# First normalisation on one engine, and constant products on both sides of a barrier

### What does this kernel compute?

```python
x = x + _L0_conv_ref(_gn(x), w_in, w_qk, w_out, rel_bias)   # x: (4, 64, 64, 1024)
x = x + _L1_conv_ref(_gn(x), W, b, threshold)

def _gn(v, G=32, eps=1e-5):              # 32 groups along the last axis of 1024
    g = v.reshape(B_, H_, W_, G, C_ // G)
    m = jnp.mean(g, axis=(1, 2, 4), keepdims=True)
    s = jnp.var(g, axis=(1, 2, 4), keepdims=True)
    return ((g - m) / jnp.sqrt(s + eps)).reshape(v.shape)

def _L0_conv_ref(x, w_in, w_qk, w_out, rel_bias):
    xr = jnp.einsum('bcft,hc->bhft', x, w_in).reshape(B, h * f, T)   # 8 heads, f = 64
    v = xr.reshape(B, h, f, T).transpose(0, 1, 3, 2)
    qk = jnp.einsum('bct,dc->bdt', xr, w_qk)             # then split into q and k
    sim = (jnp.einsum('bhnd,bhmd->bhnm', q, k) + bias) * f ** -0.5
    out = jnp.einsum('bhnm,bhmd->bhnd', softmax(sim), v).transpose(0, 1, 3, 2)
    return jnp.einsum('bhft,ch->bcft', out, w_out)

def _L1_conv_ref(coeffs, W, b, threshold):
    gated = coeffs * sigmoid(jnp.einsum('bcnd,ed->bcne', coeffs, W) + b)
    return jnp.where(jnp.abs(gated) < threshold, 0.0, gated)
```

### Which lines change?

All eight rows are normalised by VectorE. ScalarE's three scalings and GpSimd's three additions go, and the waits on them turn into waits on the eighth row. Of TensorE's six constant products behind the barrier three stay; four more run ahead of it, so there are seven in all.

```diff
--- before.py
+++ after.py
@@ -60,8 +60,6 @@
 PIECES = UNITS + 1
 SW = 32 + 2 * NH
 SQBUFS = 8
-DVE_NORM = (0, 1, 2, 4, 5)
-POOL_NORM = (3, 6, 7)
 PE_SQ = tuple(n for n in range(NT) if n % 8 in (1, 4, 6) or n == NT - 1)
 DVE_SQ = tuple(n for n in range(NT) if n not in PE_SQ)
 QT = T // TG
@@ -291,7 +289,6 @@
         tr_rdy, tr_read = sem("mixed_transposed"), sem("mixed_transposed_read")
         mom_rdy, gm_rdy, var_rdy, root_rdy = (sem(n) for n in ("moments", "group_means", "variance", "root"))
         off_rdy = sem("offsets_ready")
-        xs_act, xn_pool = sem("xr_scaled"), sem("xr_normalised_pool")
         xn_dve, xt_bank, xh_rdy, xlo_rdy = (sem(n) for n in ("xr_normalised", "xr_transposed", "xr_head", "xr_rest"))
         kc_ld = sem("krow_loaded")
         init_v = sem("ones_columns")
@@ -614,15 +611,13 @@
                 mm = pe.matmul(ps[GROUP * g:GROUP * (g + 1), 2, 0:2 * TB].rearrange("p (s k) -> p s k", s=2),
                                ones[:, 0:GROUP], by_tile[:, g], start=True, stop=True)
             mm.then_inc(gm_rdy, 1)
+            idle_products(bank(0), 4)
             end_phase(pe, 1)
-            idle_products(bank(0), 6)
+            idle_products(bank(0), 3)
 
             for half in range(2):
                 for q in range(TB // 2):
-                    if 4 * half + q in DVE_NORM:
-                        pe.wait_ge(xn_dve, DVE_NORM.index(4 * half + q) + 1)
-                    else:
-                        pe.wait_ge(xn_pool, POOL_NORM.index(4 * half + q) + 1)
+                    pe.wait_ge(xn_dve, 4 * half + q + 1)
                     for k in range(CB):
                         mm = pe.transpose(bank(CB * half + k)[:, q * P:(q + 1) * P],
                                           xrT[:, 4 * half + q, k * P:(k + 1) * P], ident)
@@ -931,10 +926,6 @@
 
             act.wait_ge(wqk_ld[1], 16)
             wqk_head(1)
-            act.wait_ge(off_rdy, 1)
-            for k in POOL_NORM:
-                nc.scalar.activation(xrT[:, k, :], xrT[:, k, :], ACT.Identity, bias=zero[:, 0:1],
-                                     scale=rstd[:, k:k + 1]).then_inc(xs_act, 1)
             act.wait_ge(late_ld, 32)
             nc.scalar.activation(QA[0][MROW:KROWS, :], basemask[MROW:KROWS, :], ACT.Identity, bias=basec[MROW:KROWS, 0:1],
                                  scale=basea[MROW:KROWS, 0:1]).then_inc(base_rdy, 1)
@@ -963,8 +954,7 @@
             def v_head(h):
 
                 if h == 1:
-                    act.wait_ge(xn_dve, len(DVE_NORM))
-                    act.wait_ge(xn_pool, len(POOL_NORM))
+                    act.wait_ge(xn_dve, TB)
                     act.wait_ge(v_hi, 1)
                 else:
                     act.wait_ge(pv_done, h * TB - TB)
@@ -1126,11 +1116,6 @@
             for s in range(2):
                 mset = nc.gpsimd.memset(V[s][:, :, VW - 1:VW], 1.0)
             mset.then_inc(init_v, 1)
-            pool.wait_ge(off_rdy, 1)
-            for i, k in enumerate(POOL_NORM):
-                row = xrT[:, k, :].rearrange("p (f h) -> p f h", h=NH)
-                pool.wait_ge(xs_act, i + 1)
-                nc.gpsimd.tensor_tensor(row, row, off[:, k, :].unsqueeze(1).to_broadcast((P, NF, NH)), ALU.add).then_inc(xn_pool, 1)
             def wqk_rest(h):
 
                 cols = slice(h * P, (h + 1) * P)
@@ -1138,8 +1123,7 @@
                 nc.gpsimd.tensor_tensor(wqkL[:, :, cols], wqk_in[:, :, cols], wqkH[:, :, cols], ALU.subtract).then_inc(wq_pool, 1)
 
             wqk_rest(1)
-            pool.wait_ge(xn_dve, len(DVE_NORM))
-            pool.wait_ge(xn_pool, len(POOL_NORM))
+            pool.wait_ge(xn_dve, TB)
             alone(pool)
             nc.gpsimd.tensor_copy(V[0][:, :, VHI:VHI + NF], of_head(0)).then_inc(v_hi, 1)
             v_rest(0)
@@ -1279,7 +1263,7 @@
             nc.vector.tensor_tensor(off[:, :, :], nmr[:, :].unsqueeze(2).to_broadcast((P, TB, NH)),
                                     wsum[:, 0:NH].unsqueeze(1).to_broadcast((P, TB, NH)), ALU.mult).then_inc(off_rdy, 1)
             dve.wait_ge(off_rdy, 1)
-            for k in DVE_NORM:
+            for k in range(TB):
                 row = xrT[:, k, :].rearrange("p (f h) -> p f h", h=NH)
                 nc.vector.scalar_tensor_tensor(out=row, in0=row, scalar=rstd[:, k:k + 1],
                                                in1=off[:, k, :].unsqueeze(1).to_broadcast((P, NF, NH)),
```

### What did one profiled run look like?

One profiled execution on the slowest core, in us unless ns is written; L12 is line 12 of the kernel. 1 busy time (PEld: TensorE's weight loads), 2 busy tenths in 40 slices (PEclk: granted clock), 3 DMA queues, 4 the chain that ended last, 5 costly groups with the idle time before them and its releaser, 6 DMA issues.

```text
span 492.3 us, 9751 instructions; the slowest of 8 cores (487.2 to 492.3 us)
## 1 busy us (share of the span) xinstructions
PE 457.2 (93%) x3928; PEld 248.0 (50%) x3928; DVE 368.1 (75%) x542; ACT 313.8 (64%) x452; POOL 189.6 (39%) x143
## 2 busy tenths in 40 slices
PE   0799879899999999999999998999999999999995
PEld 0244336456565656565666556444444444444444
DVE  1497857999898989898989997756666666665234
ACT  2559856979798989878888887753343433433222
POOL 0000026525171818172736681224453544545222
PEclk9889988989999999999999999999999999999998
DMA  7999937000505131332111260031111111111111
GB/s 205 328 340 328 303 131 105 28 9 1 162 15 121 57 101 76 62 115 51 41 34 49 103 239 4 1 81 59 43 65 44 43 65 43 65 43 65 64 44 64
DMA packets 22844, 46.74 MB, mean 95 GB/s; under 512 B 8768, under 2 KB 11328, under 8 KB 21776
## 3 DMA queue, kind: packets, MB, share of 16 engines
q1 hardware_dynamic: 22800, 46.13, 30.5%
HBM read 34.93 MB, written 8.42 MB: 88 GB/s over the span
## 4 chain that ended last, share of the span: by engine, by line
PE 70%; DVE 17%; ACT 5%; DMA 4%; issue 2%; POOL 0%; SPq 0%; DVEq 0%; ACTq 0%; POOLq 0%
PE ps L881 25%; PE ps L643 7%; DVE mxp L1314 5%; DVE area L1331 4%; PE ps L672 4%; PE ps L593 4%; PE ps L712 3%; PE ps L713 3%; PE ps L598 3%; PE ps L580 3%; PE ps L736 2%; PE ps L738 2%; DMA xT<-x 2%; DVE xrT L1505 2%; PE ps L744 2%
## 5 line engine op out<-in xcount | busy, mean ns | idle before, releaser
L881 PE MATMUL ps<-area,WH 128*128 128x512 f16 (+1 forms) x496 | 143.3, 372 | 1.1 <-POOL area L1158 1.1
L881 PE MATMUL ps<-area,WL 128*128 128x512 f16 (+1 forms) x248 | 92.2, 372 | 0.0
L1086 POOL TENSOR_TENSOR area<-area 128x1024 f16<-128x1024 f32 x25 | 54.3, 2172 | 84.6 <-ACT area L998 79.2
L1314 DVE TENSOR_REDUCE mxp<-ps 128x1 f32<-128x512 f32 x128 | 80.0, 677 | 2.1 <-PE ps L676 1.4
L998 ACT ACTIVATE area<-area 128x1024 f16<-128x1024 f32 x64 | 67.7, 1057 | 12.7 <-PE ps L744 11.3
L881 PEld LDWEIGHTS ps<-area,WH 128*128 128x128 f16 x496 | 48.3, 98 | 51.7 <-POOL area L1158 1.6
L993 ACT ACTIVATE area<-ps 128x512 f32<-128x512 f32 x128 | 69.1, 588 | 7.0 <-PE ps L717 4.9
L1171 POOL TENSOR_TENSOR yT<-xrT,xT 128x512 f32<-128x512 f32 (+1 forms) x32 | 40.4, 1264 | 75.1 <-DVE xrT L1507 75.1
L1331 DVE TENSOR_TENSOR area<-area 128x1024 f16<-128x1024 f32 x39 | 58.4, 1501 | 9.8 <-ACT area L998 9.6
L1505 DVE TENSOR_TENSOR xrT<-area,yT 128x512 f32<-128x512 f32 (+1 forms) x33 | 45.3, 1371 | 23.3 <-ACT yT L1060 20.0
L1039 ACT ACTIVATE area<-xT,nmr,rstd 128x512 f32<-128x512 f32 x32 | 26.0, 816 | 39.3 <-DVE xT L1466 39.0
(11 more groups left out here) (183 smaller groups left out, 793.1 us busy)
## 6 DMA issues: line engine op xcount, KB each, us to landing
xT<-x SPq DMA_DIRECT2D x16, 1024.0 KB, 15.2
xT<-x_own SPq DMA_DIRECT2D x8, 1024.0 KB, 7.1
out<-yT SPq DMA_DIRECT2D x31, 256.0 KB, 2.4
xT<-W SPq DMA_DIRECT2D x8, 512.0 KB, 5.0
WL<-w_qk SPq DMA_DIRECT2D x1, 1792.0 KB, 22.8
area<-bias_vectors SPq DMA_DIRECT2D x16, 96.0 KB, 3.3
area<-area SPq DMA_DIRECT2D x24, 64.0 KB, 2.2
area<-bias_vectors SPq DMA_DIRECT2D x16, 48.0 KB, 6.3
```

The costliest lines, as they stand in the source:

```text
L881: mm = pe.matmul(bank(n % 4)[:, 0:z - a], wp[:, k, e * P:(e + 1) * P], gp[s][:, k, a:z], start=(k == 0 and l == 0), stop=(k == TB - 1 and ...
L1086: nc.gpsimd.tensor_tensor(Plo[j % 2], P32[j % 2], Phi[j % 2], ALU.subtract).then_inc(lo_pool, 1)
L1314: nc.vector.tensor_reduce(mxp[:, i, half:half + 1], MB, AX.X, ALU.max).then_inc(m_free, 1)
```

### How fast was the old version?

| | before |
|---|---|
| median of 3 runs | 493.42 us (491.6 to 510.07) |
| profiled execution, its own time | 494.26 us |
| profiled span, slowest core (core 1) | 492.3 us |
| spans of the 8 cores | 487.2 to 492.3 us |
| busy: TensorE, VectorE, ScalarE, GpSimd | 93%, 75%, 64%, 39% |
| chain that ended last: TensorE, VectorE | 70%, 17% |

### Did it help?

The edit hardly moved the run time (-0.41%).

| | before | after |
|---|---|---|
| ratio, after to before | | 0.9959 (95%: 0.9942 to 0.9977) |
| that ratio of 493.6 us | | -2.0 us (-2.9 to -1.1) |
| profiled execution, its own time | 494.26 us | 491.28 us |
| profiled span, slowest core (core 1) | 492.3 us | 489.5 us |
| spans of the 8 cores | 487.2 to 492.3 us | 486.3 to 489.5 us |

The medians over all executions (493.62 us before, 507.81 us after, 20 each) can't be compared, because 8 of the 20 before and 12 of the 20 after had a die at a lower clock; the ratio is of the undisturbed ones.

The account below looks back on a forecast made before the run. TensorE's constants behind the barrier were the bound, VectorE's rows afterwards. Rows ending at 79.0 us put the projection at 79.65 instead of 81.2 us; 1.2 of that 1.5 us carried through gave 492.2 us, 8 in 10 between 490.0 and 494.6.

Parts of the forecast that it names:

- the rows: VectorE behind the first barrier: seven short rows and one long take 7.3 us, against 6.70 us for five before.
- what is carried to the end: From first projection to kernel end: of 1.5 us gained at the projection, 1.2 us reaches the end.
- what bounds the stretch, on core 1: Behind the first barrier: TensorE's twelve constant matmuls (6.98 us) delay the transposes before; VectorE's rows set the time after.
- the barrier comes 0.4 us later: First barrier: four products ahead end near 70.85 us, delaying it some 0.4 us; rows begin at 71.7 us.
- The four products: TensorE ahead of the barrier: four constant products at full clock take 2.6 us, about 0.32 us a matmul.
- the forecast of the projection: First projection, after transposes and VectorE's first rest: starts about 79.65 us, 1.5 us before 81.2 us.
- what each half is worth: Rows' move and products' move: one joint sum, 1.2 us gain; rows alone go from 6.70 to 7.3 us.
- the way to the other side: Ahead of the barrier: clock falls despite filling, four products take 4.6 us, barrier 2.2 us late, kernel 494.2 us; no separate chance.

### Why the prediction came true, and which of its steps did not

The time was forecast at 492.2 us, 1.2 us under before, and measured at 0.9959 (0.9942 to 0.9977) of before, which is 2.0 us less. The direction and the range held; several terms did not, and the two largest misses, on the rows and on what is carried to the end, both made the gain too small. The range was 4.6 us wide and would have held twice the forecast gain or none.

**The main cause.** TensorE's constant products held up the transposes behind the barrier, and they did so at half clock. Before, TensorE idled about 2.5 us ahead of the barrier, and on six of eight cores the granted clock fell from 1.00 to 0.50, the 1.2 GHz level; on core 1 the twelve matmuls of constants then took 6.98 us, against 4.11 us on a core where it stayed. With four products put ahead of the barrier and all six kept behind it, rows untouched, the clock stayed at 1.00. The stretch, which is the time from the last moments product (the last real matmul ahead of the barrier) to the first projection, fell from 11.9 us on the mean core (13.1 on the slowest) to 10.9 us on every core; the kernel took 0.9969 (0.9948 to 0.9991) of before. The clock by itself accounts for this down to 11.4 us, where the split rows stop the transposes, as on the two cores of before whose clock did not fall. The last half microsecond goes with TensorE, and no longer VectorE, being the last to reach the barrier: VectorE's five rows then took 5.72 us in place of 6.72 us. The whole change made it 10.8 us. The eight rows moved to VectorE alone, with the constants left as they were, gave 12.2 us and a ratio of 0.9996 (0.9974 to 1.0018): nothing. The Trainium skill, "TensorE: Matmul & The Clock Gate", section "What's actually happening", says that this clock is passed or gated by how busy TensorE has been lately. The traces agree: with TensorE idle ahead of the barrier the clock fell on 28 of 32 cores in four kernels, and with products there on none of 32.

**Right: what bounds the stretch, on core 1.** That TensorE's constants and not the rows set the start of the transposes held on six cores. It was read from the slowest core alone. On cores 0 and 7 the clock never fell and the split rows already set the pace, at 11.4 us. After the change the rows set the time, as forecast, up to the end of the long row; behind it the transposes, 0.66 us for each row, keep step with rows that start 0.66 us apart.

**Right: the barrier comes 0.4 us later.** From the last moments product to VectorE's first instruction behind the barrier it took 70.81 - 68.00 = 2.81 us before and 70.87 - 67.66 = 3.21 us after. But the rows started only 0.2 us later (3.47 against 3.29 us), since that first instruction took 0.23 us in place of 0.44. The four products took 2.85 us and not the forecast 2.6: 0.36 us a matmul, where the forecast had 0.32.

**Mis-sized: the rows.** Forecast 7.3 us for seven short rows, 0.8 us each, and one long one; the count was right, one long row of 1651 ns beside GpSimd's subtraction, but the eight took 6.59 us. The 0.8 us was the pace beside GpSimd's small copies (rows of 875 ns, one every 0.80 us). The four rows behind the subtraction, with GpSimd idle, took 740 ns and started 0.66 us apart. This 0.7 us and the later start's missing 0.2 us, less 0.1 us that the last row's end lay further ahead of the projection, are the difference between 11.65 us, which the forecast of the projection amounts to (79.65 - 68.00), and the 10.8 us measured.

**Wrong: what is carried to the end.** The sum took 1.5 us off at the projection (from 81.2 us, the end of the transposes; the projection itself had started at 81.06 us) and let 1.2 us of it through. On core 1 the projection came 2.3 us sooner, on the mean core 1.1 us, and from there to the end nothing was given back (409.8 us before, 410.0 us after). A part of the gain is that the slowest core lies less far behind the others. With the rows on VectorE, three products behind the barrier and none ahead, the slowest core's span was on average 2.0 us shorter than that of the kernel before beside it (489.9 against 491.9 us), and the mean core's 1.4 us (488.3 against 489.8); with rows split, four ahead and six behind it was 1.2 and 0.7 us. The clock fits this. In the 36 comparable executions of the kernel before that ran beside the experiments, 67 of the 288 core readings had a mean clock under 0.983 (lowest 0.977); with the rows moved alone, which gained nothing, it was 18 of 80, in the two kernels just named 4 and 0 of 80, and in the kernel after 0 of 64. How the 2.0 us of the whole change divides stays open: its interval reaches to the mean core's 1.1 us, and beside it the spans of the single cores of the kernel before are known for one execution only.

**Missing: what each half is worth.** The forecast gave one sum for both halves, with the rows' move as a cost of 0.6 us (7.3 against 6.70 us). Their effects do not add. With the rows split, three products fewer behind the barrier gave 11.4 us (the rows' limit) and four more ahead gave 10.9 us; with eight rows on VectorE, three fewer behind gave 10.8 us on the mean core without any ahead, ratio 0.9961 (0.9942 to 0.998). There the move was worth 0.8 us on the cores at 10.6 us, and little of it was speed: the rows took 6.55 us in place of 6.72. The rest is their order. With the split, VectorE's last row is row 5, and the twelve transposes of rows 5, 6 and 7 follow its end; with all eight on VectorE the last is row 7, and four follow. From the end of VectorE's rows to the projection it took 1.4 us with the split and 0.75 us without. So there are two ways to the same end: keep the clock up ahead of the barrier, or put less behind it and let VectorE alone do the rows. Either gets almost all of what the stretch gives, their ratios do not tell them apart, and the change does both.

**Did not come: the way to the other side.** It was that the clock falls in spite of the four products, makes them take 4.6 us and delays the barrier by 2.2 us. They took 2.85 us at a granted clock of 1.00.

### What carries over to other kernels?

Filler work that is meant to keep TensorE's clock up belongs where the engine would otherwise idle, here ahead of a barrier, and not behind it, where it stands in front of real work and, once the clock has fallen, takes up to 1.7 times as long (6.98 against 4.11 us here). Read such a stretch on every core, not on the slowest alone: whether the clock falls differs from core to core in one execution (six of eight here), and a chip's time is that of its slowest core. When work is split between engines, look at which piece is finished last and how much of the next engine's work still stands behind it. Before moving work between engines to shorten a stage, ask which limit lies second; here it lay half a microsecond behind the first.

### What did the runs show that I had not expected?

- Who arrives last at the barrier changed the pace of two other engines. With TensorE last, VectorE's first instruction behind it took 0.23 us and GpSimd's first two copies 1.25 us; with VectorE last, 0.44 and 0.84 us. In the kernels with split rows GpSimd's additions then began 2.1 us behind VectorE's first row and not 1.5, and VectorE's five rows took 5.72 us in place of 6.72 us. The traces show how: with VectorE last, its third row started 0.15 us behind GpSimd's first addition and took 1.76 us (core 0 of the kernel before); with TensorE last it started 0.66 us ahead of that addition and took 0.88 us, so two of the five rows were long and not three. This is why four products ahead of the barrier helped beyond the clock: 10.9 us, where the same split rows allowed 11.4 us with full clock and VectorE last. TensorE's clock is not the reason, as the five rows also took 6.72 us on the cores where it stayed at 1.00 and VectorE was last. The Trainium skill, "SBUF — State Buffer", section "Who interferes with whom", says that a VectorE instruction with two inputs in SBUF contends with a GpSimd instruction that reads SBUF. The rows agree in that a row took 1634 to 1770 ns beside a GpSimd addition or subtraction and 737 to 880 ns otherwise, small GpSimd copies included. That this contention also decides the first instructions behind the barrier is my reading and was not isolated.
- The six matmuls of constants left behind the barrier took 2.17 us at full clock and 4.18 us at half. With the rows on VectorE, three products behind and none ahead, the cores where the clock fell earliest (0, 2 and 6) came out only 0.6 to 0.7 us later than the others (11.2 or 11.3 us against 10.6), and on four of those others it had fallen too: at full clock the transposes wait for rows anyway (0.78 us on the core where it stayed).
